# Parity keys, a relu gate and two more experts in fp16 halves, in a fused attention and experts kernel on eight cores

## The chip, the cores and the metric

One Trainium2 chip runs the same program on 8 cores; each core takes one half (128 tokens) of one of the four sequences, plus that sequence's last token, so a tile has TC = 129 columns. Nothing is exchanged between cores. The metric is the time of the slowest core in device microseconds. PE is TensorE (PEld its weight loads), DVE VectorE, ACT ScalarE, POOL GpSimd, SP the engine that issues the transfers.

## The reference

Four layers are added to x in turn: a mask-and-sigmoid attention of 64 columns, a mixture of 16 experts, a causal attention of 16 heads of 16, and a recurrent "thought" with four steps. What the change touches:

```python
# experts: x is the normed token, E = 16, D = 256, the best 4 of 16 are kept in router_scores
gate_up = einsum('th,ehd->etd', x, gate_up_proj) + gate_up_proj_bias
gate = minimum(gate_up[..., ::2], 7.0);  up = clip(gate_up[..., 1::2], -7.0, 7.0)
glu = gate * sigmoid(gate * 1.702)
out = einsum('etd,edh->eth', (up + 1.0) * glu, down_proj) + down_bias   # times router score, summed over e
# attention: q = x @ Wq.T, k and v from the context of 64 columns
scores = where(causal, q_h @ k_h.T / 4, lowest);  attn = softmax(scores);  out_h = attn @ v_h
```

## The kernel before, in words

Everything is kept transposed: features on the 128 partitions (KT = 2 tiles of them), tokens along the free dimension. Each engine has its program written out in order by hand; the engines meet only through semaphores.

**Transfers.** SP issues the inputs, then expert 1, the constants (`pack`), experts 2, 3, 0, 4 to 9, the first four chunks of the chain weights (`stage`, 4 places), experts 10 to 15, and then the chunks 4 to 12, each after `chain_lo` says that the place is free (L320). An expert is 768 KB, 1536 fp32 columns (WE), of which gate and up are 1024 and down is 512.

**Experts.** Each engine runs a loop over e. TensorE (loop after `scores_out`): `gate_up(e)`, the score spreads of `score_groups(e)`, and `down(e - 3)`. The first matmuls of gate_up make `up` in bank 2 + e % 2, the rest `gate` in bank e % 2; down adds to bank 4. In fp32 a gate_up is 8 matmuls (16 records, L448) and a down 4 (8 records, L466). Experts 1, 2 and 3 (`split(e)`) have their weights as a high and a low fp16 half, and each product is three fp16 matmuls: 24 in gate_up (L445), 12 in down (L463). ScalarE: `ups(e)` (two Identity activations from PSUM with the bias, L780), `swishes(e)` (L789), for split experts `highs(e - 2)` (h to fp16, L793), and the high halves of the chain chunks (L817). VectorE: `gates(e)` (add bias, minimum, L1069), `ups(e)` (clamp, L1075), `products(e - 2)` (h = t * u, L1089), `scored(e)` (u times score, L1081), the low halves of the chunks (L1094). GpSimd: the low half of h for split experts (L949). The chunks come at iterations 5, 5, 6, 7, 8, 8, 9, 10, 11, 11, 12, 13, 14 by a formula.

**Scores of the experts.** Each score row is spread over the partitions by a matmul with a picked one-hot (L489), three experts in a group, and copied to scB by ScalarE (L810). Groups 0 to 3 are spread at iteration 2, the last two at iteration 3.

**Keys.** A score matmul contracts over all 128 partitions, eight heads, so each head needs a copy of the keys with the other heads zeroed: `km`, 16 heads in two halves. VectorE makes the high ones (L1101), GpSimd the low ones (L961), spread over iterations 5 to 15, GpSimd after k_lo (L952) and v_lo (L954).

**After the experts.** x2 (L1131), its norm, then by the hand-written orders: the last token's query and attention, the own queries, `scores.j` for 8 pairs of heads (three fp16 matmuls of 512 columns, L552, and one that adds the mask, L553), maxima on VectorE (L1259), exponentials on ScalarE, transposes (`turn`), values, the projection, and beside them the thought's four steps of small matmuls, then broadcast and the last norm.

## Time and profile before

| | |
|---|---|
| median of 3 runs (lowest to highest) | 134.99 us (134.91 to 135.03) |
| the profiled execution | 134.83 us |
| its span, slowest core | 133.0 us |
| spans of the eight cores | 131.1 to 133.0 us |
| busy: TensorE, VectorE, ScalarE, GpSimd | 112.8, 98.3, 61.1, 43.1 us |
| chain that ended last: TensorE, VectorE, issue | 58%, 23%, 11% |
| transfers | 17.56 MB, full until about 50 us |

The stages, by the timeline: the first attention to 24 us, norm and router to 30, experts to 84.2, norm, last token and own queries to 94, attention's scores and values and the thought to 126, broadcast and output to the end. The busy time counts an instruction from start to end; successive ones on an engine overlap by some 0.1 us, so the distance of starts is what a stage is made of. A wait is put down to the semaphore that came last.

### The profile page before, as it was taken

How to read it: one execution, taken by the hardware profiler on the slowest of the kernel's cores; microseconds unless marked ns; L12 is line 12 of the kernel's file. 1: busy time of each engine (PE TensorE's matmuls, PEld its weight loads, DVE VectorE, ACT ScalarE, POOL GpSimd, SP SyncE). 2: the span in 40 equal slices, each digit the busy share in tenths (PEclk: the TensorE clock that was granted, in tenths of full speed). 3: DMA queues.
4: the chain of work that ended last, by engine and by line, in shares of the span. 5: the costliest groups of instructions: out<-in, count | busy, mean ns of one | idle time of the engine just before them, and what ended most of it. 6: DMA issues, size and time to landing. Idle time of an engine off the chain costs nothing.

```text
span 133.0 us, 3071 instructions; the slowest of 8 cores (131.1 to 133.0 us)
## 1 busy us (share of the span) xinstructions
PE 112.8 (85%) x1143; PEld 88.2 (66%) x1143; DVE 98.3 (74%) x339; ACT 61.1 (46%) x146; POOL 43.1 (32%) x65
## 2 busy tenths in 40 slices
PE   6899999889989996558599998979999699696930
PEld 1466736649889996558599998766445589474610
DVE  0179996447665599999999987365689989779451
ACT  3108798516785643422446665202077983110200
POOL 3104989820001299999600000020000110117101
PEclk9999999999999999999869999995999999555555
DMA  2999999999999995211623200000000000000001
GB/s 69 160 300 286 336 347 298 342 371 316 342 344 341 337 314 150 79 24 59 150 86 94 68 0 0 0 5 0 0 0 5 2 0 5 5 0 5 0 0 39
DMA packets 5072, 17.56 MB, mean 132 GB/s; under 512 B 705, under 2 KB 1025, under 8 KB 5058
## 3 DMA queue, kind: packets, MB, share of 16 engines
q1 hardware_dynamic: 5058, 17.37, 41.9%
q8 instruction: 9, 0.15, 0.4%
q14 instruction: 5, 0.04, 0.1%
HBM read 17.24 MB, written 0.13 MB: 131 GB/s over the span
## 4 chain that ended last, share of the span: by engine, by line
PE 58%; DVE 23%; issue 11%; POOL 3%; ACT 3%; POOLq 1%; DVEq 0%
PE bank L448 12%; PE bank L330 8%; PE bank L466 8%; DVE chain L1094 4%; PE bank L445 3%; DVE g L1069 2%; PE bank L552 2%; DVE mx L1259 2%; DVE slots L1101 2%; DVE h L1089 2%; PE bank L678 2%; PE bank L570 2%; PE bank L361 2%; PE bank L374 2%; PE bank L377 1%
## 5 line engine op out<-in xcount | busy, mean ns | idle before, releaser
L448 PE MATMUL bank<-xn,slots 128*128 128x129 f32 x208 | 27.0, 285 | 0.0
L448 PEld LDWEIGHTS bank<-xn,slots 128*128 128x128 f32 x208 | 25.7, 201 | 0.0
L466 PE MATMUL bank<-h,slots 128*128 128x129 f32 x104 | 14.3, 284 | 6.4 <-DVE h L1089 6.4
L466 PEld LDWEIGHTS bank<-h,slots 128*128 128x128 f32 x104 | 12.6, 193 | 7.3 <-DVE h L1089 7.3
L789 ACT ACTIVATE t<-g 128x258 f32<-128x258 f32 x16 | 6.7, 417 | 19.9 <-DVE g L1069 19.9
L330 PE MATMUL bank<-ones 128*128 128x512 f16 x41 | 14.0, 485 | 1.5 <-POOL mhalf L891 1.2
L1069 DVE TENSOR_SCALAR g<-bank,gb 128x129 f32<-128x129 f32 x32 | 9.7, 344 | 4.6 <-PE bank L448 3.2
L1094 DVE SCALAR_TENSOR_TENSOR chain<-stage,chain 128x512 f16<-128x512 f32 x13 | 11.4, 892 | 0.7 <-ACT chain L817 0.7
L972 POOL TENSOR_TENSOR crstd<-cvar,mhalf 128x1 f32<-128x1 f32 x5 | 2.7, 548 | 28.0 <-DVE cvar L1196 28.0
L961 POOL TENSOR_TENSOR slots<-k,pack 128x256 f16<-128x256 f16 x16 | 11.5, 756 | 0.0
L780 ACT ACTIVATE u<-bank,ub 128x129 f32<-128x129 f32 x32 | 9.8, 358 | 0.9 <-PE bank L448 0.8
L908 POOL TENSOR_TENSOR slots<-slots 128x1536 f16<-128x1536 f32 x3 | 9.3, 3104 | 0.3 <-ACT slots L730 0.3
L330 PEld LDWEIGHTS bank<-ones 128*128 128x128 f16 x41 | 4.7, 122 | 6.9 <-issue 3.3
L1081 DVE TENSOR_TENSOR u<-u,scB 128x258 f32<-128x258 f32 x16 | 8.8, 558 | 0.6 <-ACT scB L810 0.6
L942 POOL TENSOR_TENSOR rstd<-vare,mhalf 128x2 f32<-128x2 f32 x2 | 1.4, 708 | 23.1 <-DVE vare L1029 23.1
L853 ACT ACTIVATE slots<-bank,nb 128x256 f32<-128x256 f32 x16 | 6.7, 473 | 4.5 <-DVE nb L1260 4.4
L1089 DVE TENSOR_TENSOR h<-t,u 128x258 f32<-128x258 f32 x16 | 8.3, 523 | 0.0
L817 ACT ACTIVATE chain<-stage 128x512 f16<-128x512 f32 x13 | 7.7, 613 | 0.0
L949 POOL TENSOR_TENSOR hh<-h,hh 128x258 f16<-128x258 f32 x3 | 2.0, 652 | 17.0 <-ACT hh L793 17.0
L1003 DVE MAX8 top<-scB 128x8 f32<-128x256 f32 x18 | 6.7, 412 | 0.0
L552 PE MATMUL bank<-slots,q 128*128 128x512 f16 x24 | 6.5, 380 | 0.0
L1007 DVE MATCH_REPLACE8 scB<-top,scB 128x256 f32<-128x256 f32 x16 | 6.4, 408 | 0.0
(257 smaller groups left out, 230.4 us busy)
## 6 DMA issues: line engine op xcount, KB each, us to landing
slots<-in_experts SPq DMA_DIRECT2D x16, 768.0 KB, 18.5
stage<-in_chain SPq DMA_DIRECT2D x13, 256.0 KB, 4.0
pack<-in_pack SPq DMA_DIRECT2D x1, 607.0 KB, 8.4
late<-in_late SPq DMA_DIRECT2D x1, 256.0 KB
xT<-in_xT SPq DMA_DIRECT2D x1, 129.0 KB, 2.3
wkv<-in_wkv SPq DMA_DIRECT2D x1, 128.0 KB, 3.2
out_x<-slots SPq DMA_DIRECT2D x1, 128.0 KB, 1.8
ctx<-in_ctx SPq DMA_DIRECT2D x1, 96.2 KB, 2.3
```

The source lines that it names most:

```text
L330: pe.matmul(b[:, :], ones16[:, :], ones16[:, :].unsqueeze(1).broadcast_to([P, 4, P]), start=True, stop=True)
L448: mm = pe.matmul(o, w32(e, which, kt, m), xn[:, kt, :], start=(kt == 0), stop=(kt == KT - 1))
L466: mm = pe.matmul(o, w32(e, 2, kt, m), h[:, e % RING, kt, :], start=False, stop=(last and m == kt == KT - 1))
L552: pe.matmul(scores_bank(j)[:, :], q16[:, qp, 2 * j // HPT, :], km[:, kp, two, :], start=(n == 0), stop=False)
L780: act.activation(u[:, e % RING, m, :], bank[2 + e % 2][:, m * TC:(m + 1) * TC], ACT.Identity, scale=scale, bias=ub1[:, e, m:m + 1]).then_i ...
L817: act.activation(chain16[:, 0, c], stage_chunks[:, i % NSTAGE, :], ACT.Copy, scale=WS).then_inc(chain_hi, 1)
L908: pool.tensor_tensor(w[:, WE:2 * WE], split_stage(i), w[:, 0:WE], ALU.subtract).then_inc(w_lo, 1)
L961: pool.tensor_tensor(km[:, 1, hd, :], k16[:, 1, hd // HPT, :], const("hmask")[:, hd % HPT:hd % HPT + 1].broadcast_to([P, SEQ]), ALU.mult). ...
L1069: dve.tensor_scalar(g[:, e % RING, m, :], bank[e % 2][:, m * TC:(m + 1) * TC], gb[:, e, m:m + 1], GLIM * scale, ALU.add, ALU.min).then_inc ...
L1081: dve.tensor_tensor(u[:, e % RING], u[:, e % RING], over(scB[:, e, :]), ALU.mult).then_inc(u_scored, 1)
L1089: dve.tensor_tensor(h[:, e % RING], t[:, e % RING], u[:, e % RING], ALU.mult).then_inc(h_done, 1)
L1094: dve.scalar_tensor_tensor(chain16[:, 1, c], stage_chunks[:, i % NSTAGE, :], WS, chain16[:, 0, c], ALU.mult, ALU.subtract).then_inc(chain_ ...
```

## The change

Five things are changed together.

1. **Late splits.** Experts 9 and 12 also become fp16 halves, during the experts: ScalarE casts the high half (`late_split`), VectorE makes the low one (`late_low`), each in two parts (gate and up 1024 columns, down 512), into the slots of experts 1 and 2 once those are used. ScalarE does them at iterations 5 (9, gate and up), 8 (9 down, 12 gate and up), 11 (12 down), VectorE one iteration later. Their h goes through highs and GpSimd's low like that of 1 to 3.
2. **Relu gate.** ScalarE takes the gate, as relu(7 - gate - bias), and the swish computes on 7 minus that. VectorE takes `up`: add bias and minimum from PSUM; the maximum goes into the multiply by the score, so the clamp instruction is gone. The score rows carry the scale 1/64 or 64 of split or other experts, so a mixed group needs two copies.
3. **Parity keys.** Heads 2j and 2j + 1 lie in the same 32 partitions. Two copies of the keys (even heads, odd heads) in two halves replace the sixteen: four VectorE instructions of 512 columns, at its iterations 16 and 17; GpSimd makes none. `scores` contracts over 32 partitions, in batches of 3, 3 and 2 pairs, the three of a batch in different groups of 32; the mask matmuls come first, as steps of their own (`masks`). The banks of scores and turns are given anew.
4. **Score groups.** Group 0 is expert 0 alone, then threes; two groups are spread at each of the iterations 2, 3, 4.
5. **Chunks by a table.** 4, 4, 5, 5, 7, 7, 8, 10, 10, 11, 11, 13, 13.

```diff
-FIRST_CHUNK = 5
-KM_FIRST = FIRST_SPLIT + NSPLIT + 2
+LATE_SPLITS = {9: 1, 12: 2}
+SPLITS = list(range(FIRST_SPLIT, FIRST_SPLIT + NSPLIT)) + list(LATE_SPLITS)
+WG = KT * 2 * D
+GROUPS = [range(0, FIRST_SPLIT)] + [range(i, min(NE, i + GROUP)) for i in range(FIRST_SPLIT, NE, GROUP)]
+KEYS_AT = FIRST_SPLIT + NSPLIT + 1
+CHUNK_AT = (4, 4, 5, 5, 7, 7, 8, 10, 10, 11, 11, 13, 13)
...
-            "own_spread last_query last_scores own_q last_turn last_values scores.0 scores.1 scores.2 last_column scores.3 "
-            "scores.4 scores.5 last_project scores.6 scores.7 aggregate turn.0 turn.1 turn.2 values.0 turn.3 first.0 values.1 "
+            "own_spread last_query masks.0 last_scores own_q last_turn last_values scores.0 masks.1 scores.1 last_column "
+            "last_project masks.2 scores.2 aggregate turn.0 turn.1 turn.2 values.0 turn.3 first.0 values.1 "
...
+        kpar = flat[:, 0:KT * 2 * SEQ].bitcast(F16).rearrange("p (a k r c) -> p a k r c", a=2, k=KT, r=2)
+        kpar_experts = -(-KT * 2 * SEQ // WE)
...
+        late_parts = sorted(((e, half) for e in LATE_SPLITS for half in range(2)), key=lambda x: x[0] + 3 * x[1])
+        def late_half(e, part_):
+            return slots[:, LATE_SPLITS[e], :].bitcast(F16)[:, part_ * WE:(part_ + 1) * WE]
...
-            return [i for i in range((NE + GROUP - 1) // GROUP) if max(2, 1 + i // 2) == e]
+            return [i for i in range(len(GROUPS)) if 2 + i // 2 == e]
...
-            return bank[j % 3]
+            return bank[(0, 1, 2, 3, 5, 4, 0, 1)[j]]
...
-            return bank[(j + 3) % 4]
+            return bank[(2, 3, 5, 0)[j % 4]]
...
+                if e in LATE_SPLITS:
+                    pe.wait_ge(late_lo, late_parts.index((e, 0)) + 1)
...
+                    pe.wait_ge(hlo_done, SPLITS.index(e) + 1)
+                    if e in LATE_SPLITS:
+                        pe.wait_ge(late_lo, late_parts.index((e, 1)) + 1)
...
+            def masks(b):
+                for j in batches[b]:
+                    if j == 3:
+                        pe.wait_ge(x2t_ready, 1)
+                    elif j == 4:
+                        pe.wait_ge(xn_hi, 1)
+                    elif j == 5:
+                        pe.wait_ge(q_ready, 1)
+                    elif j >= 6:
+                        pe.wait_ge(p_exp, 2 * (j - 6) + 2)
+                    pe.matmul(scores_bank(j)[:, :], identb[:, :], over(maskb[:, :]), start=True, stop=False)
+            def scores(b):
                 pe.wait_ge(q_ready, 1)
-                pe.wait_ge(kmhi_ready, NH)
-                pe.wait_ge(kmlo_ready, NH)
+                pe.wait_ge(kpar_ready, 2 * 2)
                 for n, (kp, qp) in enumerate(((0, 0), (1, 0), (0, 1))):
-                    pe.matmul(scores_bank(j)[:, :], q16[:, qp, 2 * j // HPT, :], km[:, kp, two, :], start=(n == 0), stop=False)
-                pe.matmul(scores_bank(j)[:, :], identb[:, :], over(maskb[:, :]), start=False, stop=True).then_inc(s_mm, 1)
+                    for j in batches[b]:
+                        rows_ = slice(j % 4 * 32, j % 4 * 32 + 32)
+                        mm = pe.matmul(scores_bank(j)[:, :], q16[rows_, qp, j // 4, :], kpar[rows_, kp, j // 4, :, :], start=False, stop=(n == 2))
+                        if n == 2:
+                            mm.then_inc(s_mm, 1)
...
-                    act.activation(u[:, e % RING, m, :], bank[2 + e % 2][:, m * TC:(m + 1) * TC], ACT.Identity, scale=scale,
-                                   bias=ub1[:, e, m:m + 1]).then_inc(u_raw, 1)
+                    act.activation(g[:, e % RING, m, :], bank[e % 2][:, m * TC:(m + 1) * TC], ACT.Relu, scale=-1 / WS if split(e) else -1.0,
+                                   bias=gb[:, e, m:m + 1]).then_inc(g_done, 1)
...
-                act.activation(t[:, e % RING], g[:, e % RING], ACT.Gelu_apprx_sigmoid, scale=1 / scale).then_inc(swish_done, 1)
+                act.activation(t[:, e % RING], g[:, e % RING], ACT.Gelu_apprx_sigmoid, scale=-1.0, bias=limit[:, :]).then_inc(swish_done, 1)
+            def late_split(e, half):
+                c = late_columns(half)
+                act.wait_ge(in_w[e], 16)
+                act.wait_ge(acc_mm, LATE_SPLITS[e] + 1)
+                act.activation(late_half(e, 0)[:, c], slots[:, e, c], ACT.Copy, scale=WS).then_inc(late_hi, 1)
...
                 if split(e - 2):
                     highs(e - 2)
+                for late_e, half in late_parts:
+                    if late_e - 4 + 3 * half == e:
+                        late_split(late_e, half)
...
-                for hd in range(NH):
-                    if KM_FIRST + hd * (NE - 1 - KM_FIRST) // NH == e:
-                        pool.wait_ge(k_lo, 1)
-                        pool.wait_ge(acc_mm, km_experts)
-                        pool.tensor_tensor(km[:, 1, hd, :], k16[:, 1, hd // HPT, :], const("hmask")[:, hd % HPT:hd % HPT + 1].broadcast_to([P, SEQ]),
-                                           ALU.mult).then_inc(kmlo_ready, 1)
...
-                    dve.tensor_scalar(g[:, e % RING, m, :], bank[e % 2][:, m * TC:(m + 1) * TC], gb[:, e, m:m + 1], GLIM * scale,
-                                      ALU.add, ALU.min).then_inc(g_done, 1)
-                dve.tensor_scalar(u[:, e % RING], u[:, e % RING], scale * (1 + GLIM), scale * (1 - GLIM), ALU.min, ALU.max).then_inc(u_done, 1)
+                    dve.tensor_scalar(u[:, e % RING, m, :], bank[2 + e % 2][:, m * TC:(m + 1) * TC], ub1[:, e, m:m + 1], scale * (1 + GLIM),
+                                      ALU.add, ALU.min).then_inc(u_raw, 1)
...
-                dve.tensor_tensor(u[:, e % RING], u[:, e % RING], over(scB[:, e, :]), ALU.mult).then_inc(u_scored, 1)
+                dve.scalar_tensor_tensor(u[:, e % RING], u[:, e % RING], scale * (1 - GLIM), over(scB[:, e, :]), ALU.max, ALU.mult).then_inc(u_scored, 1)
...
+            def late_low(e, half):
+                c = late_columns(half)
+                dve.wait_ge(late_hi, late_parts.index((e, half)) + 1)
+                dve.scalar_tensor_tensor(late_half(e, 1)[:, c], slots[:, e, c], WS, late_half(e, 0)[:, c], ALU.mult, ALU.subtract).then_inc(late_lo, 1)
...
+                dve.wait_ge(acc_mm, kpar_experts)
+                dve.tensor_scalar(kpar[:, kp, :, par, :], k16[:, kp], const("parity")[:, par:par + 1], None, ALU.mult).then_inc(kpar_ready, 1)
...
+                for late_e, half in late_parts:
+                    if late_e - 3 + 3 * half == e:
+                        late_low(late_e, half)
+                if e >= NE:
+                    for par in range(2):
+                        keys_of(e - NE, par)
```

## Rows read from the trace of the kernel before

**Rows 1.** busy by stretch, core 6: from:to, length, busy us (count) per engine, PEclk, DMA, GB/s
```profile
...
51.06:66.10 15.04, 10.26 (x81) 9.69 (x82) 15.04 (x27) 4.96 (x14) 14.42 (x18) 0.98 0.30 78
66.10:80.90 14.80, 14.78 (x121) 14.59 (x119) 14.08 (x46) 8.25 (x22) 0.00 (x0) 0.91 0.20 58
...
```

**Rows 2.** the waits of TensorE in 48 to 66: total, times, longest
```profile
...
PE bank L466 <- DVE h L1089: 6.0, 4, 1.9
...
```

**Rows 3.** chain of waits in order of time: start, length, engine, what, line, count
```profile
...
32.15 1.44 PE bank L445 x24
...
42.13 0.69 PE bank L463 x12
...
53.93 0.52 DVE g L1069 x2
...
64.68 1.45 PE bank L466 x8
...
66.13 3.13 PE bank L448 x16
...
70.16 1.79 PE bank L448 x16
...
71.94 0.89 PE bank L466 x8
...
84.21 0.44 DVE x L1131
...
95.02 0.22 PE bank L553
...
```

**Rows 4.** groups by line and shape, whole span: busy us, mean ns, idle before
```profile
...
L817 ACT ACTIVATE chain<-stage 128x512 f16<-128x512 f32 x13 | 7.7, 613 | 0.0
...
L789 ACT ACTIVATE t<-g 128x258 f32<-128x258 f32 x16 | 6.7, 417 | 19.9 <-DVE g L1069 19.9
...
L729 ACT ACTIVATE slots<-slots 128x1536 f16<-128x1536 f32 x3 | 4.4, 1477 | 0.9 <-DMA slots<-in_experts 0.9
...
L949 POOL TENSOR_TENSOR hh<-h,hh 128x258 f16<-128x258 f32 x3 | 2.0, 652 | 17.0 <-ACT hh L793 17.0
...
L820 ACT ACT_TABLE_LOAD x1 | 1.3, 1283 | 0.0
...
```

**Rows 5.** the same groups, VectorE, 70 to 80 (GpSimd idle)
```profile
...
L1094 DVE SCALAR_TENSOR_TENSOR chain<-stage,chain 128x512 f16<-128x512 f32 x5 | 3.4, 688 | 0.0
...
L1101 DVE TENSOR_SCALAR slots<-k,pack 128x256 f16<-128x256 f16 x7 | 1.7, 281 | 0.0
...
L1075 DVE TENSOR_SCALAR u<-u 128x258 f32<-128x258 f32 x4 | 1.2, 288 | 0.0
...
```

**Rows 6.** timeline at 78: start, length, engine, line, operation, operands
```profile
...
78.07 0.42 DVE L1089 TENSOR_TENSOR h<-t,u 128x258 f32<-128x258 f32 x1
78.41 0.42 DVE L1081 TENSOR_TENSOR u<-u,scB 128x258 f32<-128x258 f32 x1
...
```

**Rows 7.** timeline, 47 to 51, while GpSimd works
```profile
...
46.97 1.61 POOL L952 TENSOR_TENSOR k<-kT,k 128x512 f16<-128x512 f32 x1
...
47.49 1.65 DVE L1094 SCALAR_TENSOR_TENSOR chain<-stage,chain 128x512 f16<-128x512 f32 x1
...
48.54 1.56 POOL L954 TENSOR_TENSOR vals<-val,vals 128x512 f16<-128x512 f32 x1
...
50.93 0.83 DVE L1081 TENSOR_TENSOR u<-u,scB 128x258 f32<-128x258 f32 x1
...
```

**Rows 8.** spans of the cores
```profile
...
core 2: 131.1 us, clock 0.895
...
```

**Rows 9.** the waits of TensorE in 30 to 39
```profile
...
PE bank L489 <- ACT scB L810: 0.5, 1, 0.5
...
```

**Rows 10.** busy by stretch, 0 to 36
```profile
...
0.00:36.00 36.00, 33.18 (x172) 21.42 (x172) 22.75 (x93) 20.06 (x41) 16.16 (x31) 1.00 0.93 287
...
```

**Rows 11.** timeline, the fourth maxima
```profile
...
98.50 0.69 DVE L1259 TENSOR_REDUCE mx<-bank 128x2 f32<-128x512 f32 x1 [0.35 <-PE bank L553]
...
```

More of the change, by code:

```diff
@@ L242, in split, with late_columns @@
         def split(e):
-            return FIRST_SPLIT <= e < FIRST_SPLIT + NSPLIT
+            return e in SPLITS
         def split_stage(i):
             return slots[:, RAW_AT + i, :]
+        late_parts = sorted(((e, half) for e in LATE_SPLITS for half in range(2)), key=lambda x: x[0] + 3 * x[1])
+        def late_columns(half):
+            return slice(WG, WE) if half else slice(0, WG)
+        def late_half(e, part_):
+            return slots[:, LATE_SPLITS[e], :].bitcast(F16)[:, part_ * WE:(part_ + 1) * WE]
         def w32(e, which, kt, m):
@@ L265, in score_groups, with group_of @@
         def score_groups(e):
-            return [i for i in range((NE + GROUP - 1) // GROUP) if max(2, 1 + i // 2) == e]
+            return [i for i in range(len(GROUPS)) if 2 + i // 2 == e]
+        def group_of(e):
+            return [i for i in range(len(GROUPS)) if e in GROUPS[i]][0]
         def over(ap, n=KT):
@@ L276, in chip_program @@
         NP = NH // 2
+        BATCH = 3
+        batches = [range(i, min(NP, i + BATCH)) for i in range(0, NP, BATCH)]
         def scores_bank(j):
-            return bank[j % 3]
+            return bank[(0, 1, 2, 3, 5, 4, 0, 1)[j]]
         def turn_bank(j):
-            return bank[(j + 3) % 4]
+            return bank[(2, 3, 5, 0)[j % 4]]
         run_order = orders()
@@ L295, in expert @@
             def expert(e):
-                into = split_stage(e - FIRST_SPLIT) if split(e) else slots[:, e, :]
+                into = split_stage(e - FIRST_SPLIT) if FIRST_SPLIT <= e < FIRST_SPLIT + NSPLIT else slots[:, e, :]
                 sp.dma_start(into, a["experts"][e]).then_inc(in_w[e], 16)
@@ L462, in down @@
                             for wp, hp in ((0, 0), (0, 1), (1, 0)):
-                                mm = pe.matmul(o, w16(e, wp, 2, kt, m), hh[:, e % RING, hp, kt, :], start=False, stop=False)
+                                mm = pe.matmul(o, w16(e, wp, 2, kt, m), hh[:, e % RING, hp, kt, :], start=False,
+                                               stop=(last and m == kt == KT - 1 and wp == 1))
                     else:
@@ L486, in scores_out @@
                     pe.wait_ge(scB_ready, i - 1)
-                for e in range(i * GROUP, min(NE, (i + 1) * GROUP)):
-                    j = e % GROUP
+                for j, e in enumerate(GROUPS[i]):
                     mm = pe.matmul(bank[7 - i % 2][:, j * TC:(j + 1) * TC], pick16[:, e:e + 1].broadcast_to([P, P]), sc16[:, :],
@@ L769, in _, with gates @@
             act.activation(xh[:, 0], xn[:, :, :], ACT.Copy).then_inc(xhi_ready, 1)
[L771 to L778 removed]
+            def gates(e):
+                act.wait_ge(gate_mm, e + 1)
                 for m in range(KT):
[L780 to L781 removed]
+                    act.activation(g[:, e % RING, m, :], bank[e % 2][:, m * TC:(m + 1) * TC], ACT.Relu, scale=-1 / WS if split(e) else -1.0,
+                                   bias=gb[:, e, m:m + 1]).then_inc(g_done, 1)
             def swishes(e):
[L784 removed]
                 act.wait_ge(g_done, 2 * e + 2)
@@ L808, in scores_spread @@
                 act.wait_ge(scB_mm, i + 1)
-                n = min(NE, (i + 1) * GROUP) - i * GROUP
-                act.activation(scB[:, i * GROUP:i * GROUP + n, :], pairs(bank[7 - i % 2][:, 0:n * TC], n), ACT.Copy,
-                               scale=1 / SS).then_inc(scB_ready, 1)
+                for alike in (True, False):
+                    es = [e for e in GROUPS[i] if split(e) == alike]
+                    if es:
+                        take = slice(es[0] - GROUPS[i][0], es[-1] - GROUPS[i][0] + 1)
+                        ins = act.activation(scB[:, GROUPS[i][0]:GROUPS[i][-1] + 1, :][:, take, :],
+                                             pairs(bank[7 - i % 2][:, 0:len(GROUPS[i]) * TC], len(GROUPS[i]))[:, take, :], ACT.Copy,
+                                             scale=(1 / WS if alike else WS) / SS)
+                ins.then_inc(scB_ready, 1)
             def chunk(i):
@@ L823, in _ @@
                 if e < NE:
-                    ups(e)
+                    gates(e)
                     if e == 1:
@@ L1106, in _ @@
                 if e < NE:
-                    gates(e)
                     ups(e)
@@ L1123, in _ @@
                     scored(3)
-                for hd in range(NH):
-                    if KM_FIRST + hd * (NE - KM_FIRST) // NH == e:
-                        keys_in_rows(hd)
+                for late_e, half in late_parts:
[4 more added lines that the diff above has]
+                        keys_of(e - NE, par)
                 for i in range(NCHUNK):
-                    if FIRST_CHUNK + i * (NE - 1 - FIRST_CHUNK) // NCHUNK == e:
+                    if CHUNK_AT[i] == e:
                         chunk(i)
```

75 lines of the change are left out of this document (31 added, 44 removed).

## The prediction

> **What bounds the kernel now.** I read the busy time of each engine by stretch first, then who waited for whom on TensorE, and last the chain of waits and the timelines around the places that these name.
>
> The table by stretch [rows 1] splits the experts in two. From 51.06 to 66.10 VectorE is busy for all of the 15.04 us and TensorE for 10.26; GpSimd, with 14.42, works beside VectorE. From 66.10 to 80.90 TensorE is busy throughout, GpSimd is idle, and the granted clock falls to 0.91 on the mean. So the first stretch is bound by VectorE and the second by TensorE. The waits of TensorE in 48 to 66 [rows 2] say the same: four waits, 6.0 us in all, for h, that is for VectorE's product ahead of a down projection.
>
> The prices of an expert on TensorE come from the chain of waits [rows 3]: fp32 gate_up 1.79, fp32 down 0.89, together 2.68; in fp16 halves 1.44 and 0.69, together 2.13. Two rows there stand at the lower clock: a down of 1.45 and a gate_up of 3.13 instead of 0.89 and 1.79. The same answer has x2, the end of the experts, at 84.21.
>
> **The change, part by part.** The profiled execution took 134.83 us (span 133.0, and 1.83 around it); the median of the runs is 134.99, so 0.16 is added at the end.
>
> *Experts 9 and 12 in halves.* TensorE saves 2 x (2.68 - 2.13) = 1.1 us. ScalarE gets, for each, a cast of 1024 columns and one of 512. Casts of 1536 and 512 columns take 1.48 and 0.61 [rows 4], so 1024 is about 1.05 between them, and an expert 1.7. VectorE gets the same columns as differences: 512 cost 0.69 alone [rows 5]; 1024 is bounded by 0.69 and 1.38, and I take 1.2, nearer to the upper end since only a small fixed part is paid once; 1.9 an expert. They stand at VectorE's iterations 6, 9, 9 and 12, three or more ahead of the matmuls that read them.
>
> *Gate and up change engines.* ScalarE has two activations and one swish per expert as before, and the gate now goes straight on to the swish. VectorE loses the clamp of 0.29 [rows 5] in each expert; the max goes into the multiply by the score. A product and the scored behind it start 0.34 apart [rows 6]; I keep that price for the fused form, which has the same two SBUF inputs (bounds 0.34 and, were the clamp paid inside, 0.54). VectorE also meets `up` first, which TensorE finishes about 0.9 before `gate`.
>
> *Keys.* 16 VectorE instructions (0.28 each when alone, [rows 5]) and 16 GpSimd ones go, most of the 14.42 us above. Four VectorE instructions of 512 columns come behind the experts' iterations. No row has that shape: 0.28 from below (the row of 256 columns) and 0.56 from above; I take 0.35, 1.4 in all, beside the last two downs (1.8 on TensorE), so nothing of it is on the path. If that cover were gone, 1.4.
>
> *What GpSimd's leaving does.* While its tensor_tensors run, a product or a scored takes 0.83 instead of 0.42 and a chunk as much as 1.65 [rows 7] instead of 0.69 [rows 5]. This is what made VectorE's iteration 4.4 us there: TensorE's downs follow each other at that distance though it needs 2.68. After: ups 0.52 (as the gates' pair in [rows 3]), scored 0.34, product 0.34 make 1.20, plus two chunks at 0.62 each 2.45, or plus late halves 1.9 in iteration 9 alone, 3.1. An iteration below 2.68 hides behind TensorE, and iterations 13 to 15 give the 0.4 back. So the four waits, 6.0, go. With TensorE no longer idle a third of the time, I expect the dip behind them to go as well: 1.34 + 0.56 = 1.9. That clock is a choice: core 2, with nearly the same program, has no dip there and ends 1.9 earlier [rows 8].
>
> *Score groups.* TensorE's wait of 0.5 for scB [rows 9] goes, since two groups instead of four stand in front of gate_up 3; the matmuls themselves are only moved.
>
> *What is late next.* The new table puts chunks 0 to 3 in iterations 4 and 5, where also GpSimd's k_lo and v_lo stand (1.61 and 1.56, [rows 7]), and the first late half. I walk it with the durations above. TensorE starts gate_up 6 at 44.6 (today 45.3, less the 0.5 for scB and what is lost in seams). VectorE ends chunks 0 and 1 at 45.1, then ups 5 and product 3: 46.0. ScalarE's high 0.42 (the swish's shape) and GpSimd's low 0.65 [rows 4]: 47.1, for a down that TensorE could start at 46.4: wait 0.7. Behind that high ScalarE casts the late half and chunk 2, ready at 48.0; VectorE gets past GpSimd's k_lo (to 48.7) at 49.3 and past v_lo with chunk 3 at about 50.8; ups 6 and product 4 make h at 51.7. TensorE, through down 3 and gate_up 7, is there at 49.6: wait 2.1. Further on, the high and low of expert 9 come 0.4 after gate_up 12, which is now shorter; expert 12's are in time. New waits: 3.2. Bounds: nothing, if the chunks slip past GpSimd, and 6.2, if each of the four old waits stays half as long besides.
>
> *GpSimd's small rows* (3.9 us) now run behind iteration 14, beside the last products. TensorE has 2.7 us of downs there, and the two products behind them may each lose 0.4; the slack covers both. Transfers: up to chunk 3, 10.1 MB precede; at 287 GB/s [rows 10] they land at 35, well ahead of iteration 4 at 43. (That is ten experts of 0.79 MB, 0.62 of constants and 1.6 of the rest.) Chunks 4 and 5 land behind expert 15 at about 51, when ScalarE asks for them.
>
> Experts' end: -1.1 - 6.0 - 1.9 - 0.5 + 3.2 = -6.3.
>
> *Scores.* A 512-column matmul is 0.22 [rows 3]; a pair of heads now costs 3 + mask, 0.87. VectorE is what paces it: 0.69 + 0.17 per pair, with a wait of 0.35 for TensorE at the fourth [rows 11]. The masks move ahead. The nine matmuls of a batch go to three different groups of 32 rows. No row shows such a matmul. If the three of a term take the time of one, a batch is 0.66 and VectorE starts 0.25 earlier and never waits: -0.6. If each takes its 0.22, the first pair is ready after seven, 1.5 instead of 0.9: +0.6 - 0.35 = +0.25. I take -0.5, near the first, since the three share neither rows nor a bank. The Trainium skill (TensorE: Matmul & The Clock Gate, "Part 3: Packing small matmuls") says that matmuls on different row groups run concurrently; by it the term is the -0.6, and no row here shows it.
>
> Everything behind (four thought steps, 105 to 126) is left as it is, and only shifts. Sum: 134.83 - 6.3 - 0.5 = 128.0, and 128.2 against the median.
>
> **Rivals.** *A: the knot stays on other engines.* ScalarE's iteration 5 is gates 0.52 (the pair, as on VectorE), swish 0.42, high 0.42, late half 1.05, two chunks 1.22, that is 3.6, and iterations 8 and 11 come to 3.1 and 3.2, all over 2.68. For it: no slack is behind them in 7 to 9. Against: iterations 6 and 9 are only 0.94. New waits 6.2 instead of 3.2: 131.2.
> *B: no knot.* If VectorE's chunks pass between GpSimd's instructions, the 3.2 vanish: 125.0.
> *C, slower: Relu is not in ScalarE's loaded table.* Place: between gates and swish of each expert. Price: a load of 1.28 [rows 4] each way, 2.56 x 16 = 41 us. An iteration of ScalarE becomes 0.94 + 2.56 = 3.5 alone and 4.4 on average with chunks and halves, against 2.68; 16 x 4.4 = 70 from 32.7 ends the experts at 103 instead of 84: about 153. It decides as soon as one load per expert costs more than the 6.3 gained, 0.4 each. Against it: Identity and Copy alternate with the swish today and the page has no load among them. The Trainium skill (ScalarE: Activation LUTs, "Table sets: the hidden batching unit") says that relu, like copy and identity, is in every set; what the trace shows of copy and identity agrees.
> *D: VectorE is not relieved enough.* The fused scored costs 0.54, so 16 x 0.2 = 3.2 more busy, half of it seen, and the dip of the clock stays (1.9): 131.7. For it: iteration 9 is over 2.68 already. Against: after the keys have gone, VectorE has slack in 6, 8 and 12.
>
> **Chances.** Forecast 0.62 (126.3 to 129.6 by itself), A 0.14, B 0.14, C 0.04, D 0.06. The range reaches from B to A with half a microsecond beyond: 124.7 to 131.8. A difference of 0.2% (0.27 us) is what can be told from none. Faster: all but C and the worst of A and D, 0.92; same 0.03; slower 0.05.
>
> **What would show it.** x2 at about 78 instead of 84.2. VectorE below 95% busy in 52 to 66 and no 0.83 products there. TensorE's waits for h or its halves: two or three, the long one at 50 to 52. No granted clock of 0.5 between 60 and 70. Experts 9 and 12 at 1.44 + 0.69. No table load between the experts. Score matmuls of a batch starting together, and VectorE's first maxima without a wait between pairs. Wrong, if TensorE still waits four times between 50 and 66, or if x2 comes at 78 and the end does not follow by as much: then the tail, whose clock I left as it is, took it back.

## The result and the profile after

The kernel after takes 129.06 us (median of 4 runs, 128.61 to 132.27), the kernel before 135.01 in the same session. The ratio is 0.954 [0.949, 0.959], so it is 6 us faster. The profiled execution took 128.61 us (span 126.8, core 3 the slowest). The prediction was 128.2 with a range of 124.7 to 131.8.

I cut each execution at the starts of six instructions: first router matmul, x2, first maxima of the scores, the thought's first mean and its last, final output. For the slowest core of each profile, in us:

| | first router matmul | to x2 | to the maxima | to the first mean | four thought steps | to the output |
|---|---|---|---|---|---|---|
| before (core 6) | 29.2 | 55.0 | 11.1 | 8.1 | 18.5 | 8.5 |
| after (core 3) | 28.8 | 48.4 | 10.3 | 7.4 | 20.4 | 8.5 |

Over the eight cores the second column is 48.4 after. Before, it is 54.0 to 54.1 on cores 2 to 5 and 55.0 on the other four. The third is 10.3 after; before, it is 10.5 on cores 1, 2 and 4 and 11.1 on the others. The fifth is 18.5 before; after, it is 18.3 to 20.4, and 19.6 or more on six of the eight. In the session of the first four experiments many executions were disturbed on some cores; where no whole time could be compared, the stages of the profiled execution are used.

The page of the kernel after: its span, the busy time and PEclk lines of parts 1 and 2 (40 slices of the span), and groups of part 5 (count, then busy us and mean ns).

```profile
span 126.8 us, 3058 instructions; the slowest of 8 cores (124.7 to 126.8 us)
...
PE 109.4 (86%) x1167; PEld 86.0 (68%) x1167; DVE 89.6 (71%) x315; ACT 66.5 (52%) x154; POOL 32.4 (26%) x52
...
PEclk9999999999999999999999999999955555555555
...
L822 ACT ACTIVATE t<-g,limit 128x258 f32<-128x258 f32 x16 | 8.2, 513 | 0.4
...
L605 PE MATMUL bank<-pack,slots 128*128 128x128 f32 x32 | 8.0, 426 | 0.0
...
L1123 DVE SCALAR_TENSOR_TENSOR u<-u,scB 128x258 f32<-128x258 f32 x16 | 7.0, 447 | 0.8 <-ACT scB L853 0.8
```

GpSimd is busy for 32.4 us instead of 43.1 and VectorE for 89.6 instead of 98.3. The dip of the clock inside the experts is gone. But the last fall of the clock (to 0.5, the lower of its two levels, 1.2 instead of 2.4 GHz) stands at about 92 us; before, it came at about 113. L605, the transposes of the scores' results, stands in that stretch: 426 ns on the mean, 279 for the same 32 in the kernel before. The table by stretch, core 3 of the kernel after, answers to [rows 1] in its first line and shows that fall in the others:

```profile
core 3: us, PE busy (x) PEld busy (x) DVE busy (x) ACT busy (x) POOL busy (x), PEclk, DMA share, GB/s
52.00:66.00 14.00, 12.96 (x142) 12.57 (x141) 11.65 (x29) 10.51 (x24) 0.64 (x1) 1.00 0.37 113
...
88.00:92.00 4.00, 3.03 (x35) 1.44 (x33) 3.79 (x13) 3.36 (x9) 0.00 (x0) 0.95 0.02 4
92.00:96.00 4.00, 2.84 (x23) 2.77 (x24) 3.69 (x19) 3.30 (x9) 0.45 (x1) 0.50 0.00 0
96.00:100.00 4.00, 3.88 (x71) 3.42 (x70) 3.22 (x16) 3.21 (x6) 0.65 (x2) 0.50 0.00 0
```

Where VectorE was busy for every microsecond and TensorE for two thirds, VectorE is now at 83% and TensorE at 93%.

The timeline of core 3 of the kernel after, four places: TensorE's three waits (46.82, 50.87, 65.14; in brackets the idle time and who ended it), the knot behind the first two (46 to 51), the end of the experts (72 to 78), and the score matmuls (86 to 88). Columns: start, duration, engine, line.

```profile
45.96 1.04 ACT L829 ACTIVATE slots<-slots 128x1024 f16<-128x1024 f32 x1
46.72 1.16 POOL L1002 TENSOR_TENSOR k<-kT,k 128x512 f16<-128x512 f32 x1
46.82 0.86 PE L486 MATMUL bank<-hh,slots 128*128 128x129 f16 x12 [0.47 <-POOL hh L999]
46.90 1.13 ACT L862 ACTIVATE chain<-stage 128x512 f16<-128x512 f32 x2
47.55 2.41 DVE L1142 SCALAR_TENSOR_TENSOR chain<-stage,chain 128x512 f16<-128x512 f32 x2 [1.61 <-ACT chain L862]
47.84 1.57 POOL L1004 TENSOR_TENSOR vals<-val,vals 128x512 f16<-128x512 f32 x1
50.40 0.41 DVE L1131 TENSOR_TENSOR h<-t,u 128x258 f32<-128x258 f32 x1
...
50.87 1.16 PE L490 MATMUL bank<-h,slots 128*128 128x129 f32 x8 [1.34 <-DVE h L1131]
65.14 0.86 PE L486 MATMUL bank<-hh,slots 128*128 128x129 f16 x12 [1.03 <-POOL hh L999]
...
72.96 1.76 POOL L1008 TENSOR_SCALAR rows<-rows 1x512 f32<-1x512 f32 x1
73.28 0.84 DVE L1123 SCALAR_TENSOR_TENSOR u<-u,scB 128x258 f32<-128x258 f32 x1
73.80 3.29 PE L490 MATMUL bank<-h,slots 128*128 128x129 f32 x24
74.37 1.16 DVE L1149 TENSOR_SCALAR slots<-k,pack 128x512 f16<-128x512 f16 x2
75.46 0.41 DVE L1131 TENSOR_TENSOR h<-t,u 128x258 f32<-128x258 f32 x1
75.47 1.41 POOL L1010 TENSOR_TENSOR rows<-rows 1x512 f16<-1x512 f32 x1
75.80 1.50 DVE L1149 TENSOR_SCALAR slots<-k,pack 128x512 f16<-128x512 f16 x2
77.22 0.41 DVE L1180 SCALAR_TENSOR_TENSOR x<-bank,x 128x258 f32<-128x258 f32 x1
...
86.64 0.82 PE L589 MATMUL bank<-slots,q 32*128 32x512 f16 x9
87.40 0.82 PE L580 MATMUL bank<-maskb,identb 128*128 128x512 bf16 x3
```

Three things are to be seen. The knot is where it was predicted: two chunks wait for ScalarE's high halves, which stand behind the late half of 1.04, and then take 2.41 beside GpSimd's v_lo. Expert 9's low half of h makes a wait of 1.03, not 0.4. And the key copies are not hidden. The product of the last down (75.46) stands behind the first two and x2 behind the last two, and they take 1.16 and 1.50 a pair beside GpSimd instructions that touch one partition.

### The profile page after: what moved, and what is told of

Same layout as the page of the kernel before. It is cut to its first block, busy times and chain, and to the rows that moved or that the text cites. A ratio compares the mean times of both kernels' runs of the same rounds, so it can differ in the third digit from the quotient of the medians.

```text
span 126.8 us, 3058 instructions; the slowest of 8 cores (124.7 to 126.8 us)
## 1 busy us (share of the span) xinstructions
PE 109.4 (86%) x1167; PEld 86.0 (68%) x1167; DVE 89.6 (71%) x315; ACT 66.5 (52%) x154; POOL 32.4 (26%) x52
## 4 chain that ended last, share of the span: by engine, by line
PE 49%; DVE 25%; issue 12%; ACT 6%; POOL 4%; POOLq 1%; DVEq 0%; ACTq 0%
PE bank L469 9%; PE bank L349 8%; DVE mx L1308 4%; DVE chain L1142 4%; PE bank L605 4%; PE bank L466 3%; PE bank L490 3%; DVE u L1115 2%; PE bank L716 2%; DVE slots L1149 2%; PE bank L618 2%; PE bank L380 2%; PE bank L393 2%; DVE slots L1137 1%; ACT chain L862 1%
## 5 line engine op out<-in xcount | busy, mean ns | idle before, releaser
L469 PE MATMUL bank<-xn,slots 128*128 128x129 f32 x176 | 21.7, 276 | 0.0
L469 PEld LDWEIGHTS bank<-xn,slots 128*128 128x128 f32 x176 | 20.5, 191 | 0.0
L813 ACT ACTIVATE g<-bank,gb 128x129 f32<-128x129 f32 x32 | 10.0, 364 | 7.0 <-PE bank L469 6.3
L1115 DVE TENSOR_SCALAR u<-bank,ub 128x129 f32<-128x129 f32 x32 | 9.6, 343 | 1.3 <-PE bank L469 1.2
L822 ACT ACTIVATE t<-g,limit 128x258 f32<-128x258 f32 x16 | 8.2, 513 | 0.4
L605 PE MATMUL bank<-pack,slots 128*128 128x128 f32 x32 | 8.0, 426 | 0.0
L466 PE MATMUL bank<-xh,slots 128*128 128x129 f16 x120 | 7.7, 220 | 0.0
L1123 DVE SCALAR_TENSOR_TENSOR u<-u,scB 128x258 f32<-128x258 f32 x16 | 7.0, 447 | 0.8 <-ACT scB L853 0.8
L466 PEld LDWEIGHTS bank<-xh,slots 128*128 128x128 f16 x120 | 7.1, 97 | 0.1
L910 ACT ACTIVATE slots<-bank 128x512 f16<-128x512 f32 x8 | 4.7, 598 | 3.9 <-PE bank L605 3.9
## 6 DMA issues: line engine op xcount, KB each, us to landing
slots<-in_experts SPq DMA_DIRECT2D x16, 768.0 KB, 18.5
```

Of the source, the lines that this page charges most:

```text
L466: mm = pe.matmul(o, w16(e, wp, which, kt, m), xh[:, xp, kt, :], start=(n == 0), stop=(n == len(parts) - 1))
L469: mm = pe.matmul(o, w32(e, which, kt, m), xn[:, kt, :], start=(kt == 0), stop=(kt == KT - 1))
L605: mm = pe.transpose(turn_bank(j)[:, c:c + P], pr[:, hd, kt * P:(kt + 1) * P], ident)
L813: act.activation(g[:, e % RING, m, :], bank[e % 2][:, m * TC:(m + 1) * TC], ACT.Relu, scale=-1 / WS if split(e) else -1.0, bias=gb[:, e, m ...
L822: act.activation(t[:, e % RING], g[:, e % RING], ACT.Gelu_apprx_sigmoid, scale=-1.0, bias=limit[:, :]).then_inc(swish_done, 1)
L1115: dve.tensor_scalar(u[:, e % RING, m, :], bank[2 + e % 2][:, m * TC:(m + 1) * TC], ub1[:, e, m:m + 1], scale * (1 + GLIM), ALU.add, ALU.mi ...
```

## Experiments

The bare time of a run mixes the stage that an edit acts on with the clock of the tail, which differs from core to core. So the stage columns above are used, as the median over the eight cores of the profiled execution unless said otherwise.

### The kernel before without GpSimd's key copies

The 16 low copies are dropped and the second term of the scores reads the high ones, so the scores lack a low-order term.

```diff
-                        pool.tensor_tensor(km[:, 1, hd, :], k16[:, 1, hd // HPT, :], const("hmask")...
-                pe.wait_ge(kmlo_ready, NH)
-                ... km[:, kp, two, :] ...
+                ... km[:, 0, two, :] ...
```

> The kernel before, without GpSimd's 16 low key copies: the second term of each score matmul reads the high keys again, so scores are computed with the wrong low part; VectorE's 16 copies, the clamp, the chunk formula and the fp32 experts stay. Theory 1 (the waits of 48 to 66 are VectorE held up by GpSimd): a product takes 0.42 instead of 0.83 there, VectorE's iteration falls from 4.4 to about 2.7, the four waits of 6.0 us shrink below 1.5, and x2 comes at 78 to 80 instead of 84.2. Theory 2 (VectorE simply has too many instructions): the iteration stays over 3.5 us, and x2 comes after 82.

The stage to x2 fell from 54.0 to 55.0 before to 48.5 on all eight cores. The next stages were 10.5, 8.1 and 18.5 on seven cores, as on those cores of the kernel before whose third column is 10.5. The time was 136.42 (131.26 to 138.6) and is not compared. Waits of TensorE (44 to 84), then the table by stretch, core 2:

```profile
PE bank L466 <- DVE h L1081: 2.0, 3, 1.2
```

```profile
51.06:66.10 15.04, 14.61 (x130) 14.41 (x131) 15.04 (x45) 8.32 (x22) 2.70 (x3) 1.00 0.50 138
```

In the same 15.04 us TensorE works for 14.61 where it had 10.26 [rows 1]. The waits for h are 1.7 in 48 to 66 instead of 6.0 [rows 2], and 2.0 with one of 0.35 near the end. VectorE is still busy throughout, but with 45 instructions; core 2 of the kernel before ran 28 there. So the whole gain of the experts' stage, 5.5 to 6.5, is there with this one edit: VectorE was bound by GpSimd beside it, not by its own amount of work. The other edits together bring nothing more in this stage (48.4). Seven cores ended at 125.5 to 126.4, about as the kernel after does (124.7 to 126.8); one was granted 0.58 from 84 to 90, behind x2, and ended at 129.2.

The cores of the kernel before also give the price of its clock dip. This is core 2, for the second stretch of [rows 1]:

```profile
66.10:80.90 14.80, 14.05 (x124) 13.67 (x123) 14.80 (x48) 9.38 (x23) 0.00 (x0) 1.00 0.20 61
```

Without the dip VectorE is busy throughout this stretch too, and TensorE waits 0.40 once more for h. The stage is 54.1 against 55.0 on core 6. So the dip cost 0.9 to 1.0, and not the 1.9 by which the two cores' ends differ: of that, 0.4 is the start of the router and 0.6 the stage to the maxima, where core 6 was granted 0.84 from 84 to 95 and core 2 1.00.

### Late splits undone

```diff
-LATE_SPLITS = {9: 1, 12: 2}
+LATE_SPLITS = {}
```

> The changed kernel with experts 9 and 12 left in fp32; all else as changed. Theory 1 (GpSimd's leaving and the lighter VectorE made most of the gain): x2 comes 0.5 to 1.5 us later than in the changed kernel (77.2), since TensorE has 1.1 us more of matmuls but loses the 1.03 us wait of down 9 and the casts of iteration 5; the whole about 129 to 130 against 135.0. Theory 2 (the halves carry the gain): x2 at 80 or later, the whole above 132.

The stage was 47.2 instead of 48.4, and 46.7 to 48.1 over the cores. The run's time was 129.14 (127.23 to 134.6), the ratio 0.947 [0.934, 0.959]. So the splits of 9 and 12, credited with 1.1, cost 1.2 in this stage. They cost some 0.4 more at the very end: from the start of the final output to the end of the span it is 2.64 on all eight cores here and 2.98 to 3.09 in the kernel after. Why is left open. On core 3, the timeline of TensorE, VectorE and GpSimd:

```profile
46.99 0.86 PE L486 MATMUL bank<-hh,slots 128*128 128x129 f16 x12 [0.48 <-POOL hh L997]
50.36 1.16 PE L490 MATMUL bank<-h,slots 128*128 128x129 f32 x8 [0.67 <-DVE h L1129]
56.22 1.16 PE L490 MATMUL bank<-h,slots 128*128 128x129 f32 x8 [0.24 <-DVE h L1129]
...
50.00 1.66 POOL L1006 TENSOR_SCALAR rows<-rows 1x512 f32<-1x512 f32 x1
...
73.25 0.62 DVE L1147 TENSOR_SCALAR slots<-k,pack 128x512 f16<-128x512 f16 x2
74.21 0.61 DVE L1147 TENSOR_SCALAR slots<-k,pack 128x512 f16<-128x512 f16 x2
```

The waits are 1.39 instead of 2.84 on the same core, so 1.45 came with the splits. The rest is at the end of the experts. GpSimd's rows stand in its program behind the last low half of h. With expert 12 split that is at 72; without, they run at 50 to 54. The key copies then take 0.62 a pair instead of 1.16 and 1.50, and x2 follows TensorE directly. In the kernel after the last down ends 1.29 behind the one before it instead of 0.89, since its product stands behind the first two copies (75.46), and x2 starts 0.13 behind the last matmul instead of 0.04. The sum -1.1 + 1.45 + 0.4 + 0.1 is +0.85 of the 1.26 on this core; the rest is not accounted for.

### Gate and up back on their engines

ScalarE takes `up` (Identity), VectorE the gate and the clamp of 0.28, as before. Everything else is kept.

```diff
-act.activation(g[...], bank[e % 2][...], ACT.Relu, scale=-1.0, bias=gb[...])
+act.activation(u[...], bank[2 + e % 2][...], ACT.Identity, scale=WS, bias=ub1[...])
...
-dve.scalar_tensor_tensor(u, u, scale * (1 - GLIM), over(scB), ALU.max, ALU.mult)
+dve.tensor_scalar(u, u, scale * (1 + GLIM), scale * (1 - GLIM), ALU.min, ALU.max)
+dve.tensor_tensor(u, u, over(scB), ALU.mult)
```

First with the late splits in place:

> The changed kernel with gate and up back on their old engines: Identity for up on ScalarE, add and minimum for gate, the clamp and the plain multiply on VectorE. Late splits, parity keys, score groups and chunk table stay as changed. Theory 1 (GpSimd's leaving is what counts): VectorE gets 0.2 us more per iteration, 3.2 in all, of which less than 1.5 shows; x2 at 77.5 to 79. Theory 2 (the relu gate carries the gain, by the earlier start on up and the missing clamp): x2 at 80 or later. The swish falls back from 0.51 to 0.42 us.

It took 133.31 (133.15 to 135.41), ratio 0.988 [0.979, 0.997], and the stage 52.1 to 52.3: the relu gate is worth 3.7 there, far more than expected. The timeline of core 4, TensorE and VectorE:

```profile
68.20 0.86 PE L486 MATMUL bank<-hh,slots 128*128 128x129 f16 x12 [1.46 <-POOL hh L1003]
...
78.54 1.93 DVE L1152 TENSOR_SCALAR slots<-k,pack 128x512 f16<-128x512 f16 x2
80.39 0.42 DVE L1134 TENSOR_TENSOR h<-t,u 128x258 f32<-128x258 f32 x1
80.86 1.16 PE L490 MATMUL bank<-h,slots 128*128 128x129 f32 x8 [0.81 <-DVE h L1134]
```

TensorE now waits eight times, 5.9 us on this core instead of 2.84. The last wait, 0.81, comes from the keys: two copies of 1.93 beside GpSimd's rows stand ahead of the last product. Then the same edit without late splits:

> The kernel after without late splits (9 and 12 stay fp32), and with gate and up back on the engines of before (Identity ups on ScalarE, gates and clamp on VectorE). Parity keys, score groups and chunk table stay. The relu gate was worth 3.7 us of the experts' stage with the late splits in place (52.1 without it, 48.4 with it); without late splits the stage was 47.2. Theory 1: the relu gate pays because VectorE has the late halves' differences to make, and without these VectorE has room for the clamp: the stage from the first router matmul to x2 is 47.5 to 48.7, the time 128.5 to 129.5. Rival: the relu gate shortens the chain from gate_up to h whatever else VectorE does: the stage is 50 to 51, the time 131 to 132.

The stage was 48.0 (47.7 to 48.8), the time 129.16 (128.72 to 130.02), ratio 0.960 [0.951, 0.969]. Against 47.2 (46.7 to 48.1) the relu gate is worth 0.8. The expectation's first theory holds: the 3.7 belongs to both edits together. I read it so: the late halves fill VectorE's iterations, and only then does a clamp of 0.3 in each reach TensorE. The pair, relu gate and late splits, takes the stage from 48.0 to 48.4; it brings nothing.

### The chunk table undone

```diff
-CHUNK_AT = (4, 4, 5, 5, 7, 7, 8, 10, 10, 11, 11, 13, 13)
+CHUNK_AT = (5, 5, 6, 7, 8, 8, 9, 10, 11, 11, 12, 13, 14)
```

> The kernel after with the chunks at the iterations of before (5, 5, 6, 7, 8, 8, 9, 10, 11, 11, 12, 13, 14) instead of the table. Theory 1: the wait at down 4 is made by four chunks, the late half and k_lo and v_lo meeting in iterations 4 and 5; with the old places two chunks and a late half stand at 5 and one each at 6 and 7, so the knot is only spread, and new waits come at down 5 to 7: stage 48.0 to 49.0, time 128.7 to 129.7. Rival: the table is the cause of the new waits: without it they go, stage 46.5 to 47.3, time 127.0 to 128.0. Other side: iterations 8, 9 and 12 to 14 get crowded and it is over 1 us slower than the kernel after.

The stage was 49.3 to 49.6, the time 130.93 (129.37 to 131.35), ratio 0.965 [0.955, 0.976]. The table is worth 0.9. It causes its knot, but the old places cause more waits: on core 4 TensorE waited 3.1 for h in five places and 0.4 for a low half. Two of them, from its timeline:

```profile
51.72 1.16 PE L490 MATMUL bank<-h,slots 128*128 128x129 f32 x8 [0.97 <-DVE h L1131]
...
78.80 1.16 PE L490 MATMUL bank<-h,slots 128*128 128x129 f32 x8 [0.83 <-DVE h L1131]
```

### k_lo earlier on GpSimd

```diff
-KEYS_AT = FIRST_SPLIT + NSPLIT + 1
+KEYS_AT = 3
```

> The changed kernel with GpSimd's k_lo and v_lo at its iteration 3 instead of 5, where VectorE has 2.3 us without work. If the wait of 1.34 before down 4 is VectorE's chunks 2 and 3 held behind them: both chunks take 0.69 instead of 2.4 together, the wait shrinks below 0.3, and the stage of the experts falls from 48.4 to 47.0 to 47.6. If ScalarE (late half and chunk casts) sets it: under 0.4 gained.

The stage was 47.9 (47.4 to 49.4). The time was 128.73 (128.21 to 129.17), ratio 0.955 [0.949, 0.961], beside 129.04 (128.38 to 129.43) for the kernel after in the same session, and the two do not differ clearly. Chunks 2 and 3 took 1.29 instead of 2.41, and TensorE's waits for h fell to 0.2 on core 0 and 0.7 on core 3, so VectorE behind GpSimd had made most of the 1.34. The first and third wait stayed; the first is there without late splits too (0.48). On cores 6 and 7 the stage was 49.4 and 49.2, longer than in the kernel after: there ScalarE waited 2.9 and 2.7 for the transfer of the fifth chunk, elsewhere 0.9 to 1.7.

> The kernel after without late splits and with k_lo at GpSimd's iteration 3 instead of 5. Alone the first took the experts' stage from 48.4 to 47.2, the second from 48.4 to 47.8. Theory 1: both act on the same knot around iteration 5 (chunks, late half and k_lo on VectorE and ScalarE), so together they give less than the sum: stage 46.9 to 47.1. Rival: they are separate and add: 46.6 or less. Time 127.3 to 128.3 in both, with the thought's steps at 18.3 to 20.4 as the clock falls.

Together with the late splits undone it gave nothing more: 47.7, and 46.8 to 50.0 over the cores; 128.62 (128.29 to 130.33), ratio 0.960 [0.948, 0.972]. Both theories missed, since both left the spread out. The chain of waits of core 4, the slowest, says what comes next (start, duration, what):

```profile
44.79 10.11 DMA stage<-in_chain
54.90 0.02 issue
54.93 0.64 ACT chain L862
55.57 0.02 issue
55.59 0.72 DVE chain L1140 x2
...
57.88 1.48 PE bank L490 x8
59.35 3.11 PE bank L469 x16
```

The fifth chunk lands at 54.90, ScalarE has waited 3.6 for it, TensorE stands 1.95 for the product behind it, and its clock then falls (0.72 on the mean from 56 to 62; a gate_up takes 3.11 for 1.79). Core 1 of the same execution stood longer, and its clock did not fall:

```profile
58.18 1.16 PE L490 MATMUL bank<-h,slots 128*128 128x129 f32 x8 [2.69 <-DVE h L1129]
...
56.00:62.00 6.00, 3.82 (x34) 3.82 (x35) 5.54 (x15) 3.92 (x11) 0.00 (x0) 1.00 0.47 134
```

Over the eight cores ScalarE's wait for the chunk goes from 2.0 to 4.3, and TensorE's for h rises with it from 0.5 to 2.8 (cores 0, 3, 4 and 1: 2.1, 2.8, 3.6, 4.3 and 0.5, 1.3, 2.1, 2.8; stage 46.9, 47.6, 50.0, 49.1). So with the engines' waits taken out, the transfers set the stage, and they differ from core to core. In the kernel after, ScalarE's wait for that chunk is 0.7 to 1.4, and its stage is the same on all cores.

### Scores on one group of rows

All score matmuls read the first 32 rows, so the heads are wrong and only the concurrency is gone.

```diff
-rows_ = slice(j % 4 * 32, j % 4 * 32 + 32)
+rows_ = slice(0, 32)
```

> The changed kernel, with every score matmul on the first 32 rows instead of three different groups of rows: the scores are those of the wrong heads, the number and size of the matmuls the same. If the groups run beside each other: the nine matmuls of a batch take about 2.0 us instead of 0.82, VectorE's first maxima comes about 0.8 us later than now (87.5 with x2 at 77.2), and the end by 0.3 to 1.0 later. If they did not run beside each other and the 0.82 came from something else: no difference.

```profile
86.64 2.11 PE L589 MATMUL bank<-slots,q 32*128 32x512 f16 x9
88.69 0.82 PE L580 MATMUL bank<-maskb,identb 128*128 128x512 bf16 x3
```

That is its timeline on core 5: nine matmuls take 2.11 instead of 0.82, a factor of 2.6. The stage to the maxima was 11.1 on all cores (0.9 more). The next was 8.6 on core 5 (1.2 more) and 9.9 to 12.2 on the others, which were granted 0.5 earlier. So the concurrency is worth some 2.0 by core 5. The time was 135.91 (131.95 to 138.1) and is not compared.

### Matmuls that keep TensorE at work in the score stage

Seventeen matmuls of 256 columns into unused banks compute nothing needed: 7 ahead of last_project, 10 ahead of aggregate. A further kernel has 23 more in the last thought steps.

```diff
-            "last_project masks.2 scores.2 aggregate ...
+            "warm.7.7 last_project masks.2 scores.2 warm.6.10 aggregate ...
```

The kernel after, timed again in the same session, is the reference of both: 129.04 (128.38 to 129.43), ratio 0.958 [0.951, 0.966].

> The changed kernel as it is, to have it on the same chip as the other three. The stages of its cores as before: 48.4 us from the first router matmul to x2, 10.3 to the first maxima, 7.4 to the first mean of the thought, and 18.3 to 20.4 for the four thought steps, longest on the cores whose clock falls first.

> The changed kernel with 17 matmuls of 256 columns that nobody reads: 7 in TensorE's wait of 0.8 us before last_project, 10 in its wait of 1.3 before aggregate. If the clock falls at 92 because TensorE is idle in those two waits: every core keeps its upper level past 96, the transposes take 0.28 instead of 0.43, and the four thought steps take 18.3 us on all cores instead of 18.3 to 20.4; the slowest core ends 1.5 to 2 earlier. If the fall comes from something else: no difference, or 0.3 later for the added matmuls.

The time was 127.87 (127.74 to 128.05), ratio 0.950 [0.945, 0.955], 1.2 less than the kernel after, and the runs do not overlap. The thought's steps took 19.3 (18.2 to 19.8) instead of 19.8 (18.4 to 20.4); the 18.3 on all cores that the expectation gave came on two. Core 0, the table by stretch:

```profile
88.00:92.00 4.00, 4.00 (x44) 2.34 (x44) 3.79 (x13) 3.37 (x9) 0.00 (x0) 1.00 0.01 4
92.00:96.00 4.00, 2.93 (x33) 2.25 (x31) 3.69 (x19) 3.29 (x9) 0.46 (x1) 1.00 0.00 0
96.00:100.00 4.00, 3.43 (x71) 3.42 (x72) 3.73 (x18) 3.45 (x7) 0.64 (x2) 0.72 0.01 4
```

TensorE is busy for all of 88 to 92 instead of 3.03, the clock stays full through 96, and falls then. The fall is delayed, by some 5 us on this core and over 8 on cores 5 and 7, not prevented.

> The same, and 23 more such matmuls in the waits of the last three thought steps. If idle time lets the clock fall, also the part behind 105 stays at the upper level: 18.3 becomes 17 or less and the last stage (8.5) shrinks by 0.5. If the clock falls all the same, each added matmul costs 0.21 where its wait is too short: the thought steps take up to 1 us longer than with the first 17 alone.

With 40 added matmuls it was 130.18 (129.9 to 131.21), ratio 0.968 [0.961, 0.976]. The clock fell between 98 and 105 all the same, and the last stage took 9.7 instead of 8.5, so the added work stood on the path.

> As x_nolate_klo, and 17 added matmuls of 256 columns that compute nothing needed: 7 ahead of last_project, 10 ahead of aggregate, in banks not in use. In the kernel after these 17 gave 1.2 us. Theory 1: TensorE's low clock costs that at the end wherever the experts end, so the gain adds: 126.2 to 127.0. Rival: the fall of the clock is only moved by the shorter experts' stage and the added matmuls cost what they save: 127.3 to 128.3, as x_nolate_klo.

The combination gave 127.98 (126.81 to 133.63), ratio 0.950 [0.946, 0.954], with the stage at 47.5 and the thought at 18.3 (19.3 and 19.5 on two cores). The time is in the rival's range, though its mechanism is not what the stages show: the tail's gain came, but the experts' stage was 46.8 to 48.4, and the slowest core sets the time. It is no better than the 17 matmuls alone (127.87). Both beat the kernel before. Only the 17 matmuls are shown to beat the kernel after, in one session; the combination ran in another, and its interval meets the kernel after's 0.954 [0.949, 0.959], as does the 0.947 [0.934, 0.959] without late splits. Nothing here shows which of the three is the best.

## Why the prediction was right, and where it was not

The total was right within 0.9 us of the median. Its parts were less so, and large misses stood against each other, so that the nearness is in part luck.

- **GpSimd's leaving** (four waits -6.0, dip -1.9): the mechanism was right, the size too large. The kernel before without these 16 instructions was 5.5 faster in this stage on the cores that had no dip and 6.5 on those that had, not 7.9. The dip cost 0.9 to 1.0: the prediction took the stretch of two rows for its price and the difference between the ends of two cores for its proof. The new VectorE rates were right: a product from 52 to 66 takes 0.41 to 0.42, and VectorE has room.
- **Score groups** (-0.5): right. TensorE has no wait for scB between the router and 46.
- **New waits** (3.2, as 0.7, 2.1 and 0.4): 2.84 on the slowest core, as 0.47, 1.34 and 1.03, in the three places named. The sum holds and the terms are mis-sized. At down 4, v_lo did not stand ahead of the second chunk but beside it, so h was ready at 50.8, not 51.7. At down 9 the late halves made VectorE's iteration longer than TensorE's, as the prediction had written (3.1), and two chunks stood behind them, but the wait was put too low. The chunk table, which had no term but these waits, is worth 0.9 against the old places.
- **Late splits** (-1.1): the sign was wrong. Only the matmuls' saving was counted on TensorE. Against the +1.2 measured, the casts and the moved GpSimd rows cost some 2.3 through waits and the keys, and some 0.4 came at the very end. The rows and durations were those foreseen (1.04 and 0.61 on ScalarE, 1.21 and 0.69 on VectorE); what failed was the judgement that work placed "three or more ahead" is free.
- **Relu gate**: taken as a clamp of 0.29 less per expert, and hidden. The run shows 3.7 with the late splits and 0.8 without. Such a term has no value by itself; it depends on the room left under TensorE's 2.68.
- **Keys** (1.4, "nothing of it is on the path"): a copy alone takes 0.35, as taken (two 0.62). Beside GpSimd's rows, which the prediction saw there and covered with slack for products alone, two take 1.16 and two 1.50. The last down comes 0.4 later for them, and x2 0.1 more.
- **Experts' end**: x2 at 77.2 where 78 was expected. Of the -7.0, 0.4 is an earlier start of the router, so the stage gave -6.6 against -6.3. Two of its terms, the dip and the late splits, were too good by 0.9 and 2.3, and the table and the relu gate, which had no gain of their own in the sum, are worth 0.9 and 0.8 or more. So this sum came out by errors that cancel.
- **Scores** (-0.5): -0.8 to the maxima and -0.7 to the first mean, -1.5 on the slowest cores. Of the -0.8, 0.6 is the low clock that core 6 had there; against the cores of the kernel before with 10.5 it is -0.2, and the two stages give 0.9 in all. The nine matmuls took 0.82 (0.66 with full concurrency of three), and the maxima ran without a wait, as expected. The term was too small because it took VectorE for the pace and priced its start and one wait, not TensorE's time behind it: a pair of heads cost 0.87 before, and three pairs now cost 0.82 and a mask batch of 0.82. The Trainium skill (TensorE: Matmul & The Clock Gate, "Part 3: Packing small matmuls") says that matmuls on different row groups run concurrently; 0.82 against 2.11 on one group agrees.
- **The tail** ("left as it is, and only shifts"): failed. The four steps took 1.8 more on the slowest core, because the clock fell at 92 instead of 113. The prediction's last sentence named this as what would make it wrong, and gave it no term; by its own sign it was wrong here. The earlier experts and scores moved the tail by 8.5 us, and the clock's fall by 21.

So -6.6 + 1.8 - 1.5 and 0.4 from an earlier first router matmul are the 6.7 between the final outputs of the two slowest cores. The 1.8 missed in the tail stands against 1.0 more at the scores and 0.7 more at x2, and they cancel to 0.1. The rest of the difference is behind the final output, whose start lies 3.1 before the end of the span instead of 2.7; that comes with the late splits.

The rivals: A (131.2) and B (125.0) lie on either side. The knot was there, made on ScalarE and on VectorE: its wait of 1.34 is 0.67 without the late halves and 0.2 with GpSimd out of the way. C did not happen: there is no table load between the experts. D's fused multiply costs 0.42 from 52 to 66 (0.45 on the mean over all, in the page), not 0.54; its other half, late halves that fill iteration 9, is a part of the late splits' cost (the wait of 1.03). The swish, which nobody had priced, takes 0.51 with its bias operand where it took 0.42 [rows 4].

## What to carry over

Where a second engine's work stretches the bound engine's instructions, remove that work first and time it alone: here a part of one edit of five held the whole gain of its stage. Count a moved piece of work against the slack of each iteration that it enters, and then ask whether another edit has used that slack already. And where a stage in the middle gets shorter or idler, do not take the tail at its old clock: read in the trace how busy TensorE is just before it falls, and give the fall a term of its own. A dip is priced by two cores of one execution, stage by stage, and not by their ends.

## What the runs showed of the hardware

- A GpSimd instruction on one partition (1x512) slows VectorE as one on 128 partitions does: a multiply by the score took 0.84 beside it (73.28), and 0.83 beside 128 partitions [rows 7], instead of 0.42. Two key copies of 512 fp16 columns took 0.62 with GpSimd idle, and 1.50 and 1.93 beside 1x512 instructions of 0.6 to 1.8 us. In the kernel after the second such instruction ends at 76.88 and both copies by 77.30. The Trainium skill (SBUF — State Buffer, "Terms") says that VectorE and GpSimd share a port pair under an exclusive lock, held for the whole instruction, and that the loser blocks; a copy that is over only once GpSimd's is agrees. The multiply does not: by the profile, whose GpSimd spans are rough, it ended at 74.11, inside the GpSimd instruction from 72.96 to 74.72, so it took twice its time and did not wait for the end.
- Nine matmuls over 32 rows, three by three on different groups, take 0.82; on the same group 2.11, 0.23 each.
- The granted clock fell to 0.5 behind 4 us in which TensorE was busy for 3.03, and stayed at 1.00 for 4 us more where added matmuls made these 4.00. Behind a wait of 1.95 in the experts it fell too (0.72 from 56 to 62), and behind one of 2.69 on another core of that execution it did not, so the length of the wait alone does not decide it. On two cores of one and the same execution it differs: core 0 of the kernel after had 0.87 at 96 to 100, core 3 had 0.50. Why is left open.
